# Idle matmuls through a recurrence and a group norm, and one batch element's chain ahead of the other's in two attentions

## The chip, the cores and the metric

The kernel runs on the 8 NeuronCores of one Trainium2 chip, two dies of four cores. Each core computes 2 of the 16 batch elements with its own copy of the program, and no core waits for another. The metric is the device time of one execution in microseconds, that of the slowest core. Three executions of the kernel before took 162.82, 161.95 and 162.61 us, median 162.61.

## The reference

For an image x of 96 channels by 16 by 16 pixels per batch element:

```python
h = conv(x, w_i2s * mask)                      # input part of four gates, all rows
for each of the 16 image rows:                 # one after the other
    s = conv1d(_h, w_s2s) + h[row]
    o, f, i, g = split(sigmoid(s), 4)
    c = f * c + i * g
    _h = o * tanh(c)
x = x + conv1x1(all _h, w_skip * mask) + b_skip
x = x + Av.T @ group_norm(x) @ Ah              # Av, Ah: products of 16 reflections
t = tokens(x)                                  # 256 tokens of 96 channels
for layer in (0, 1):
    t = t + attention(layer_norm(t))           # 6 heads of 16, causal softmax
    t = t + experts(layer_norm(t))             # 4 experts of width 384, the best 2 weighed
```

## The kernel before, in words

The program is written engine by engine. Each engine runs its instructions in the written order, and semaphores alone tie the engines together, so moving a line moves the work in one engine's queue and nowhere else. The work has four stages.

**Recurrence.** 16 rows, the two batch elements side by side in 32 columns. For each row `hidden_gates` (TensorE, L547 and L550) multiplies the hidden state into two PSUM banks, first the gates G and F, then I and O, in 16 instructions (a 4-byte matmul is issued as two). ScalarE takes the sigmoids (L358 for G and F, L362, L364), VectorE multiplies (L1059) and scans (L1062), ScalarE takes the tanh (L366), VectorE writes the new hidden state twice (L1074, L1076), and the next row's matmuls wait for that. Behind the hidden gates `input_gates` (L531, L533) puts the next row's input part into the other banks, off the chain. `beside_gates` gives VectorE side work in each row: reflections (L957, L962), low halves of the weights (L982), maps, statistics.

**Group norm.** TensorE averages over groups with two small matmuls (L639, L642), `mix` (L577) multiplies the transposed image by the spatial map, GpSimd raises to the power of -0.5 (L304), VectorE makes `centred` (L1104) and `mixed` (L1109), and TensorE transposes `mixed` into tokens (L648).

**Attention**, for each batch element b. `transpose_tokens` (L654) turns the normalised tokens, ScalarE rounds them to `xh` (L407), VectorE keeps the rest in `xl` (L1135). `project_qk` (L665, L666, L669) makes queries and keys for three pairs of heads, ScalarE (L416) and VectorE (`split_qk`, L1140) bring them into three parts. `scores` (L695, L698, L704) and `reduce_scores` (L1147) find the largest score of each row, `make_shift` (L1154, L1155) and `transpose_shift` (L713) turn it, `copy_shift` (ScalarE) copies it. `shifted_scores` (L731 to L747) computes the scores again, less that largest one, ScalarE takes the exponentials (L431), `weighted_values` (L756) sums, `copy_pv` (ScalarE L436), `transpose_pv` (L766), `normalise_heads` (VectorE L1160, L1164), `transpose_heads` (L772), `copy_heads` (ScalarE L441), `project_heads` (L778), `add_attention` (VectorE L1171) end it. Then layer norm, a table load for Gelu on ScalarE, and the transposition for the experts (L654 again).

**Experts**, 12 slices per element (L802 to L806, Gelu L448, L821), both elements one after the other. Beside the second element's slices TensorE starts the next layer's attention of element 0.

`keep_warm(at, n)` (L514) issues n matmuls of 128 by 512 with a tile of zeros, `idle`, into a bank that holds nothing needed at that place. Nobody reads them. They stand at the start (6), at the end of the recurrence (1), in the group norm (2) and at nine places of the attentions. The tile is set to zero by VectorE (L942).

## Time and profile before

| | |
|---|---|
| median of 3 executions | 162.61 us |
| the profiled execution | 162.41 us |
| span of its slowest core (7) | 160.6 us |
| spans of all 8 cores | 158.3 to 160.6 us |
| TensorE matmuls busy | 142.1 us, 88% of the span |
| VectorE, ScalarE, GpSimd busy | 58%, 52%, 12% |
| idle matmuls (L514) | 39, 15.8 us busy |

The profile shows one execution. "Busy" of TensorE counts matmuls that overlap and idle matmuls too, so 88% is not the share in which it does needed work. Recurrence, group norm and attention are chains in which each engine waits for the one before it; the two expert stages keep TensorE busy without a break. The chain of waits is 67% TensorE, 19% VectorE, 5% ScalarE. "Granted clock" is the share of TensorE's full clock of 2.4 GHz that the throttle let through, 1.00 or 0.50 (1.2 GHz).

### The profile page before, as it was taken

The page shows a single profiled execution, that of the slowest core. Times are in us where ns is not written, and L with a number is a line of the kernel's source. Part 1 is how long each engine was busy: PE and PEld are TensorE (multiplying, and loading weights), DVE is VectorE, ACT ScalarE, POOL GpSimd, SP SyncE. Part 2 cuts the span into 40 slices and gives each one's busy share as a digit, 9 for nine tenths or more (in the row PEclk, how much of TensorE's full clock was granted, in tenths as well). Part 3 has the DMA queues.
Part 4 walks back from the last instruction along what each step waited for, and adds up shares of the span by engine and source line. Part 5 has one row for each costly group of instructions (what it writes and reads, how often), then busy time and mean ns, then how long its engine had stood idle before and what let it go on. Part 6 is the DMA issues. An engine that isn't in the chain of part 4 may idle for free.

```text
span 160.6 us, 3693 instructions; the slowest of 8 cores (158.3 to 160.6 us)
## 1 busy us (share of the span) xinstructions
PE 142.1 (88%) x1435; PEld 120.3 (75%) x1435; DVE 93.3 (58%) x365; ACT 83.2 (52%) x225; POOL 20.0 (12%) x40
## 2 busy tenths in 40 slices
PE   6657769999793999979999999989999999999992
PEld 4557657988561888756689998978577768999991
DVE  2468777777858399512118858668247341863621
ACT  3234466565581565648045645636761674465541
POOL 7820000000013000000140132000100014013000
PEclk9999999999999699995699999999999999999999
DMA  5999920000000000000000000000000000000001
GB/s 148 210 343 274 342 83 2 4 0 4 0 0 2 0 4 0 0 4 0 0 0 4 0 0 2 4 0 0 2 4 0 0 0 4 0 0 4 0 0 49
DMA packets 1376, 5.99 MB, mean 37 GB/s; under 512 B 176, under 2 KB 400, under 8 KB 1104
## 3 DMA queue, kind: packets, MB, share of 16 engines
q1 hardware_dynamic: 1200, 5.54, 11.4%
q10 hardware_dynamic: 160, 0.23, 0.4%
q8 instruction: 11, 0.18, 0.4%
q14 instruction: 5, 0.04, 0.1%
HBM read 5.57 MB, written 0.20 MB: 36 GB/s over the span
## 4 chain that ended last, share of the span: by engine, by line
PE 67%; DVE 19%; ACT 5%; issue 4%; DMA 2%; DVEq 0%
PE psum L821 11%; PE psum L514 6%; PE psum L802 4%; PE psum L756 4%; PE psum L806 3%; PE psum L803 3%; PE psum L547 3%; DVE i_cell L1062 3%; DMA lstm_w<-in_lstm 2%; PE psum L665 2%; PE psum L747 2%; PE psum L669 2%; PE psum L731 2%; PE psum L740 2%; ACT cell_tanh L366 2%
## 5 line engine op out<-in xcount | busy, mean ns | idle before, releaser
L448 ACT ACTIVATE act_h<-psum,ffn_w 128x256 f32<-128x256 f32 x48 | 22.5, 474 | 18.8 <-PE psum L806 18.8
L821 PE MATMUL psum<-ffn_w,act_h 128*128 128x96 f32 x192 | 27.9, 271 | 0.0
L821 PEld LDWEIGHTS psum<-ffn_w,act_h 128*128 128x128 f32 x192 | 25.0, 191 | 0.1
L802 PE MATMUL psum<-xh,w_high 128*128 128x256 f32 x48 | 17.3, 361 | 0.2
L514 PE MATMUL psum<-idle 128*128 128x512 f32 x39 | 15.8, 530 | 1.5 <-DVE idle L942 1.5
L547 PE MATMUL psum<-hid,lstm_w 112*48 112x32 f32 x120 | 10.4, 270 | 7.1 <-DVE hid L1076 7.0
L547 PEld LDWEIGHTS psum<-hid,lstm_w 112*48 112x48 f32 x120 | 8.6, 184 | 9.7 <-DVE hid L1074 8.4
L310 POOL TENSOR_TENSOR ln_rstd<-ln_var,half_neg 128x2 f32<-128x2 f32 x8 | 5.6, 703 | 70.5 <-DVE ln_var L1124 70.4
L806 PE MATMUL psum<-xl,w_high 128*128 128x256 f32 x48 | 13.8, 288 | 0.0
L416 ACT ACTIVATE neg_high<-psum,const 112x256 fp32r<-112x256 f32 x24 | 9.9, 473 | 7.0 <-PE psum L669 6.9
L803 PE MATMUL psum<-xh,w_low 128*128 128x256 f32 x48 | 13.5, 280 | 0.0
L1147 DVE TENSOR_REDUCE blk_max<-psum 128x6 f32<-128x768 f32 x12 | 11.4, 955 | 3.3 <-PE psum L704 3.1
L431 ACT ACTIVATE probs_T<-psum 128x384 f32<-128x384 f32 x24 | 10.2, 493 | 5.0 <-PE psum L747 5.0
L514 PEld LDWEIGHTS psum<-idle 128*128 128x128 f32 x39 | 8.8, 246 | 3.9 <-DVE idle L942 1.5
L531 PE MATMUL psum<-image,lstm_w 96*48 96x32 f32 x128 | 11.1, 268 | 0.6 <-DVE lstm_w L949 0.6
L1140 DVE TENSOR_TENSOR qk_split<-psum,neg_high 112x512 fp32r<-112x512 f32 x12 | 8.3, 688 | 5.1 <-ACT neg_high L416 5.0
L533 PE MATMUL psum<-image,lstm_w 96*48 96x30 f32 x128 | 11.1, 266 | 0.0
L1226 DVE SCALAR_TENSOR_TENSOR tok<-psum,gate,tok 128x96 f32<-128x96 f32 x28 | 7.6, 312 | 5.7 <-PE psum L821 5.4
L531 PEld LDWEIGHTS psum<-image,lstm_w 96*48 96x48 f32 x128 | 9.7, 194 | 1.3 <-DVE lstm_w L949 1.3
L550 PE MATMUL psum<-hid,lstm_w 112*48 112x32 f32 x120 | 10.5, 268 | 0.0
L802 PEld LDWEIGHTS psum<-xh,w_high 128*128 128x128 f32 x48 | 9.2, 191 | 1.5 <-issue 1.4
L358 ACT ACTIVATE zero_gf<-psum 112x32 f32<-112x32 f32 x16 | 3.2, 199 | 13.3 <-PE psum L550 10.9
(177 smaller groups left out, 330.6 us busy)
## 6 DMA issues: line engine op xcount, KB each, us to landing
ffn_w<-in_ffn SPq DMA_DIRECT2D x2, 1544.0 KB, 16.7
att_w<-in_att SPq DMA_DIRECT2D x2, 432.0 KB, 12.3
const<-in_const SPq DMA_DIRECT2D x1, 761.5 KB, 7.8
lstm_w<-in_lstm SPq DMA_DIRECT2D x1, 252.4 KB, 5.8
lstm_w<-in_lstm SPq DMA_DIRECT2D x1, 252.0 KB, 3.8
image<-in_x ACTq DMA_DIRECT2D x1, 192.0 KB, 4.0
out<-out_sb SPq DMA_DIRECT2D x2, 96.0 KB, 1.7
vecs<-in_vecs ACTq DMA_DIRECT2D x1, 34.0 KB, 5.6
```

The lines of the kernel that those rows point to most:

```text
L431: nc.scalar.activation(probs_T[:, b, h, :], own_bank(b, SCORES[h // 2][h % 2])[:, 0:3 * HALF], ACT.Exp, scale=QK_SCALE[l]).then_inc(exp_do ...
L448: nc.scalar.activation(act_h[:, b, i % 3, :], own_bank(b, HIDDEN[i % 2])[:, 0:T], ACT.Gelu, bias=part(ffn_w[l], FFN_AT, "b1")[:, i:i + 1]) ...
L514: mm(bank[at][:, 0:n], idle[:, 0:HALF], idle[:, 0:n], start=True, stop=True)
L531: mm(gate_out(r, q), wi[:, 1, q, :], x, start=True, stop=False, skip_group_check=True)
L533: last = mm(gate_out(r, q)[:, :, 1:W], wi[:, 0, q, :], x[:, :, 0:W - 1], start=False, stop=False, skip_group_check=True)
L547: mm(gate_out(r, q), ws[:, 1, q, :], hid[:, r, :, 2:W + 2], start=False, stop=False, skip_group_check=True)
L550: last = mm(gate_out(r, q), ws[:, 0, q, :], hid[:, r, :, 0:W], start=False, stop=True, skip_group_check=True)
L802: mm(out, w1_high[l][:, w], xh[:, cols], start=True, stop=False)
L803: mm(out, w1_low[l][:, w], xh[:, cols], start=False, stop=False)
L806: mm(out, w1_high[l][:, w], xl[:, cols], start=False, stop=True).then_inc(h_mm[b], 1)
L821: last = mm(out[:, t, :], act_h[:, b, i % 3, t * HALF:(t + 1) * HALF], part(ffn_w[l], FFN_AT, "w2")[:, i * C:(i + 1) * C], start=False, st ...
L1147: nc.vector.tensor_reduce(blk_max[:, b, 2 * j:2 * j + 2, :], pair, AX.X, ALU.max).then_inc(s_max[b], 1)
```

## The change

Four things change.

1. **Idle matmuls.** Before the first input gates there are 2 of 256 columns and 11 of 512 in place of 6 of 512; the zero tile is set in two halves, and the first two wait for its first half alone. Three follow each of the first two rows' input gates. Then each row of the recurrence ends with 4 (rows 1 to 9) or 3 (rows 10 to 15). After the last skip matmul stand 2 (1 before), after the image's second transposition 2 (none), after the first half of the last mix 1 (none), after the second 5 (2), and 6 before the first token transposition (none). The next layer's start has 3 in place of 6, the second attention 3 in place of 6.
2. **First attention.** In TensorE's order element 0's shifted scores, weighted values and their transpositions stand ahead of element 1's steps; `project_heads` of element 0 comes before the last shifted scores of element 1. ScalarE copies `pv` ahead of element 1's shift and values, and the heads after the second of six exponentials in place of the fourth.
3. **Second attention.** Scores of element 1 are taken between the two weighted values of element 0. VectorE normalises element 0's heads before the last reduction of element 1, and TensorE transposes and projects them before element 1's shifted scores.
4. **Tokens of layer 2.** VectorE's gate arithmetic is cut in `ranks` and `weights`, and `split_tokens` comes between them. The third split of queries and keys comes before the first reduction. Element 1's tokens are transposed with fewer idle matmuls ahead, and ScalarE rounds them after the fourth of element 0's six exponentials.

```diff
@@ scalar @@
                     for h in range(NH):
                         exp(l, 0, h)
+                    copy_pv(l, 0)
+                    copy_shift(l, 1)
                     copy_v(l, 1)
-                    copy_shift(l, 1)
-                    copy_pv(l, 0)
...
+                    copy_heads(l, 0)
                     copy_shift(l, 1)
-                    copy_heads(l, 0)
                 for h in range(NH):
                     exp(l, 1, h)
-                    if l == 0 and h == 3:
+                    if l == 0 and h == 1:
                         copy_heads(l, 0)
...
                         exp(l + 1, 0, h)
-                    round_tokens(2 * l + 2, 1)
+                        if h == 3:
+                            round_tokens(2 * l + 2, 1)
@@ tensor @@
             for r in range(2):
-                keep_warm(gf_bank(r), 1)
-            keep_warm(7, 4)
+                keep_warm(gf_bank(r), 1, T)
+            pe.wait_ge(idle_set, 2)
+            keep_warm(7, 11)
             pe.wait_ge(masked_w, 1)
             pe.wait_ge(x_loaded, 16)
             input_gates(0)
+            keep_warm(7, 3)
             input_gates(1)
+            keep_warm(7, 3)
...
+                if r < 10:
+                    keep_warm(7, 4)
+                elif r < 15:
+                    keep_warm(5, 3)
+                else:
+                    keep_warm(gf_bank(14), 3)
             skip(len(SKIP_ROWS) - 1)
-            keep_warm(2, 1)
+            keep_warm(2, 2)
             pe.wait_ge(skip_add, len(SKIP_ROWS))
             transpose_image(1)
-
+            keep_warm(3, 2)
             pe.wait_ge(gn_step, 1)
...
             mix(1, 0)
+            keep_warm(3, 1)
             pe.wait_ge(gn_step, 3)
...
             mix(1, 1)
-            keep_warm(3, 2)
+            keep_warm(3, 5)
...
+            keep_warm(3, 6)
             transpose_tokens(0, 0)
...
                     shifted_scores(l + 1, 0, 1)
-                    keep_warm(NBANKS + HIDDEN[1], 3)
+                    keep_warm(NBANKS + HIDDEN[1], 2)
                     shifted_scores(l + 1, 0, 2)
-                    keep_warm(NBANKS + HIDDEN[1], 3)
                     transpose_tokens(2 * l + 2, 1)
+                    keep_warm(NBANKS + HIDDEN[1], 1)
@@ vector @@
-            nc.vector.memset(idle[:].bitcast(F32), 0.0).then_inc(idle_set, 1)
+            for columns in (slice(0, T), slice(T, 2 * T)):
+                nc.vector.memset(idle[:, columns].bitcast(F32), 0.0).then_inc(idle_set, 1)
...
-                    for j in range(NJ):
-                        reduce_scores(l, 1, j)
+                    reduce_scores(l, 1, 0)
+                    reduce_scores(l, 1, 1)
+                    normalise_heads(l, 0)
+                    reduce_scores(l, 1, 2)
                     make_shift(l, 1)
-                    normalise_heads(l, 0)
...
-                weights[1]()
+                ranks[1]()
                 if l + 1 < LAYERS:
                     split_tokens(first + 2, 0)
+                weights[1]()
...
                     split_qk(l + 1, 0, 1)
+                    split_qk(l + 1, 0, 2)
                     reduce_scores(l + 1, 0, 0)
-                    split_qk(l + 1, 0, 2)
```

TensorE's order in one row of the recurrence, from the hidden gates (L547, L550) over the next row's input gates (L531, L533) to the next hidden gates. Before:

```order
L547 MATMUL psum<-hid,lstm_w 48x32 x2
L550 MATMUL psum<-hid,lstm_w 48x32 x2
L547 MATMUL psum<-hid,lstm_w 48x32 x2
L550 MATMUL psum<-hid,lstm_w 48x32 x2
L531 MATMUL psum<-image,lstm_w 48x32 x2
L533 MATMUL psum<-image,lstm_w 48x2x15 x2
L531 MATMUL psum<-image,lstm_w 48x32 x2
L533 MATMUL psum<-image,lstm_w 48x2x15 x2
L547 MATMUL psum<-hid,lstm_w 48x32 x2
```

After (the same helpers stand one line lower, the idle matmuls at L515):

```order
L548 MATMUL psum<-hid,lstm_w 48x32 x2
L551 MATMUL psum<-hid,lstm_w 48x32 x2
L548 MATMUL psum<-hid,lstm_w 48x32 x2
L551 MATMUL psum<-hid,lstm_w 48x32 x2
L532 MATMUL psum<-image,lstm_w 48x32 x2
L534 MATMUL psum<-image,lstm_w 48x2x15 x2
L532 MATMUL psum<-image,lstm_w 48x32 x2
L534 MATMUL psum<-image,lstm_w 48x2x15 x2
L515 MATMUL psum<-idle 128x512 x4
L548 MATMUL psum<-hid,lstm_w 48x32 x2
```

Four idle matmuls now stand between the input gates and the next row's hidden gates.

TensorE's order in the first attention, from the first weighted values of element 0 to the transposition of its sums (L766). Before:

```order
L756 MATMUL psum<-probs_T,vals 32x256 x3
L756 MATMUL psum<-probs_T,vals 32x128 x3
L678 MATMUL psum<-qkv_high,xh 128x96
L679 MATMUL psum<-qkv_low,xh 128x96
L680 MATMUL psum<-qkv_high,xl 128x96
L678 MATMUL psum<-qkv_high,xh 128x96
L679 MATMUL psum<-qkv_low,xh 128x96
L680 MATMUL psum<-qkv_high,xl 128x96
L756 MATMUL psum<-probs_T,vals 32x256 x3
L756 MATMUL psum<-probs_T,vals 32x128 x3
L713 MATMUL psum<-const,shift 128x128 x3
L766 MATMUL psum<-const,pv_sb 128x96 x4
```

After (weighted values L767, shift L724, values of element 1 L689 to L691, sums L777):

```order
L767 MATMUL psum<-probs_T,vals 32x256 x3
L767 MATMUL psum<-probs_T,vals 32x128 x3
L767 MATMUL psum<-probs_T,vals 32x256 x3
L767 MATMUL psum<-probs_T,vals 32x128 x3
L724 MATMUL psum<-const,shift 128x128 x3
L689 MATMUL psum<-qkv_high,xh 128x96
L690 MATMUL psum<-qkv_low,xh 128x96
L691 MATMUL psum<-qkv_high,xl 128x96
L689 MATMUL psum<-qkv_high,xh 128x96
L690 MATMUL psum<-qkv_low,xh 128x96
L691 MATMUL psum<-qkv_high,xl 128x96
L777 MATMUL psum<-const,pv_sb 128x96 x4
```

The second weighted values of element 0 moved ahead of element 1's projected values and shift.

TensorE's order in the second attention, from element 1's last projected values to the projection of element 0's heads (L778). Before:

```order
L680 MATMUL psum<-qkv_high,xl 128x96
L514 MATMUL psum<-idle 128x512 x2
L713 MATMUL psum<-const,shift 128x128 x3
L772 MATMUL psum<-const,heads 96x128 x2
L731 MATMUL psum<-qk_split 128x256 x2
L733 MATMUL psum<-qk_split 128x128 x2
L740 MATMUL psum<-mask_t,mask_a 128x2x64 x4
L747 MATMUL psum<-shift_T,neg_sel 128x384 x2
L731 MATMUL psum<-qk_split 128x256 x2
L733 MATMUL psum<-qk_split 128x128 x2
L740 MATMUL psum<-mask_t,mask_a 128x2x64 x4
L747 MATMUL psum<-shift_T,neg_sel 128x384 x2
L778 MATMUL psum<-att_w,heads_T 128x96 x2
```

After (heads L783, shift L724, projection L789):

```order
L691 MATMUL psum<-qkv_high,xl 128x96
L783 MATMUL psum<-const,heads 96x128 x2
L515 MATMUL psum<-idle 128x512 x2
L724 MATMUL psum<-const,shift 128x128 x3
L789 MATMUL psum<-att_w,heads_T 128x96 x2
L742 MATMUL psum<-qk_split 128x256 x2
L744 MATMUL psum<-qk_split 128x128 x2
```

The heads' transposition moved ahead of two idle matmuls and of element 1's shift, and their projection ahead of all shifted scores of element 1.

## Rows read from the trace of the kernel before

**Rows 1.** The page's first line, then one of the cores' spans.

```profile
span 160.6 us, 3693 instructions; the slowest of 8 cores (158.3 to 160.6 us)
...
core 4: 159.6 us, clock 1.000
```

**Rows 2.** Idle matmuls alone in a window, core 2 (busy, count, granted clock, DMA).

```profile
43.00:46.00 3.00, 0.77 (x1) 0.50 0.00 0
```

**Rows 3.** The same window, core 4.

```profile
43.00:46.00 3.00, 0.77 (x1) 1.00 0.00 0
```

**Rows 4.** Recurrence rows 1 and 2 of core 2, timeline (start, duration, instruction).

```profile
7.19 0.28 PE L547 MATMUL psum<-hid,lstm_w 112*48 112x32 f32 x4 [1.24 <-DVE hid L1076]
...
7.60 0.20 ACT L358 ACTIVATE zero_gf<-psum 112x32 f32<-112x32 f32 x1 [1.00 <-PE psum L550]
...
9.25 0.37 PE L547 MATMUL psum<-hid,lstm_w 112*48 112x32 f32 x4 [1.15 <-DVE hid L1076]
...
9.82 0.20 ACT L358 ACTIVATE zero_gf<-psum 112x32 f32<-112x32 f32 x1 [1.16 <-PE psum L550]
```

**Rows 5.** Core 2, all engines in two windows, PEclk behind POOL.

```profile
5.00:8.00 3.00, 1.72 (x64) 1.63 (x64) 1.66 (x6) 1.16 (x7) 2.45 (x8) 1.00 0.95 262
9.00:12.00 3.00, 1.65 (x37) 1.57 (x38) 2.21 (x10) 0.81 (x4) 0.86 (x2) 0.50 1.08 338
```

**Rows 6.** Start of core 4, TensorE timeline.

```profile
1.45 2.93 PE L514 MATMUL psum<-idle 128*128 128x512 f32 x6 [1.45 <-DVE idle L942]
5.21 0.37 PE L531 MATMUL psum<-image,lstm_w 96*48 96x32 f32 x4 [0.83 <-DVE lstm_w L949]
```

**Rows 7.** Recurrence row 14 of core 4, timeline of ScalarE and VectorE.

```profile
39.05 0.20 ACT L358 ACTIVATE zero_gf<-psum 112x32 f32<-112x32 f32 x1 [0.51 <-PE psum L550]
...
39.87 0.19 DVE L1059 TENSOR_TENSOR i_kept<-zero_gf,i_cell 48x32 f32<-48x32 f32 x1
```

**Rows 8.** Who waited for whom in core 4 (us in total, times, longest).

```profile
DVE i_kept L1059 <- ACT zero_gf L358: 2.5, 7, 0.9
```

**Rows 9.** Group norm of core 4, timeline of TensorE, VectorE.

```profile
46.48 0.37 PE L642 MATMUL psum<-gn_square,const 96*96 96x2 f32 x2
...
47.89 0.47 DVE L1104 SCALAR_TENSOR_TENSOR centred<-mix_ones,gn_neg_mean,psum 96x256 f32<-96x256 f32 x1 [0.46 <-PE psum L577]
```

**Rows 10.** First projections of core 4, timeline of TensorE.

```profile
53.80 0.41 PE L666 MATMUL psum<-xh,qkv_low 128*112 128x256 f32 x1
...
58.74 0.28 PE L666 MATMUL psum<-xh,qkv_low 128*112 128x256 f32 x1
```

**Rows 11.** First query and key splits of core 4, timeline of VectorE.

```profile
55.98 0.69 DVE L1140 TENSOR_TENSOR qk_split<-psum,neg_high 112x512 fp32r<-112x512 f32 x1 [1.71 <-ACT neg_high L416]
...
58.54 0.69 DVE L1140 TENSOR_TENSOR qk_split<-psum,neg_high 112x512 fp32r<-112x512 f32 x1 [0.59 <-ACT neg_high L416]
```

**Rows 12.** First attention of core 4, timeline of TensorE.

```profile
71.56 0.55 PE L766 MATMUL psum<-const,pv_sb 96*128 96x96 f32 x4 [1.06 <-ACT pv_sb L436]
...
74.92 0.69 PE L778 MATMUL psum<-att_w,heads_T 97*128 97x96 f32 x4
...
76.32 1.89 PE L514 MATMUL psum<-idle 128*128 128x512 f32 x7
78.37 0.43 PE L654 MATMUL psum<-const,ln_x 128*96 128x128 f32 x2 [0.17 <-DVE ln_x L1129]
```

**Rows 13.** End of the first expert layer of core 4, timeline of TensorE.

```profile
106.24 0.33 PE L695 MATMUL psum<-qk_split 48*128 48x128 f32 x2 [0.68 <-DVE qk_split L1140]
```

**Rows 14.** Second attention of core 4, timeline of TensorE and VectorE.

```profile
114.75 0.38 PE L654 MATMUL psum<-const,ln_x 128*96 128x128 f32 x2
...
126.81 0.69 PE L778 MATMUL psum<-att_w,heads_T 97*128 97x96 f32 x4
...
130.75 0.38 PE L654 MATMUL psum<-const,ln_x 128*96 128x128 f32 x2
...
124.27 0.23 DVE L1160 RECIPROCAL den<-psum 128x12 f32<-128x12 f32 x1
```

25 lines of the change are left out of this document (13 added, 12 removed).

## Prediction

> **What bounds the kernel now.** I read the cores' spans first. The slowest core has 160.6 us, core 4 has 159.6 [rows 1]. Core 7 is the slowest only because its clock fell in the first attention; I make the sum on core 4. The execution took 162.41 us, 1.8 above its slowest span, and 0.2 under the median of 162.61, so span + 1.8 is the time to compare.
>
> Then the granted clock, and the reader must not take its 1.00 at face value. One idle matmul at 43 to 46 us takes 0.77 us in core 2, whose record says 0.50 [rows 2], and the same 0.77 in core 4, whose record says 1.00 [rows 3]. No change of clock is recorded in core 4 before that point; the durations say 1.2 GHz. The projections agree: L666 takes 0.41 us at 53.8 and 0.28 at 58.7 [rows 10]. So core 4 runs at 1.2 GHz from the start to about 58 us, over the whole recurrence, the group norm and the first projections. Core 2 shows the other level: from 5 to 8 us it is granted 1.00, later 0.50 [rows 5]. What 2.4 GHz is worth in a row of the recurrence stands there side by side: from the first hidden matmul to the first sigmoid 7.60 - 7.19 = 0.41 us at 2.4 GHz, 9.82 - 9.25 = 0.57 at 1.2 [rows 4].
>
> Last the timeline of the attentions. In both, TensorE works for element 1 while element 0's chain waits, and then fills the wait for element 0's tokens with seven idle matmuls [rows 12, 14]. The expert stages are TensorE without a break; nothing in the change touches them.
>
> **The change part by part**, on core 4.
>
> *Start.* The six idle matmuls begin at 1.45 and last 2.93 us; the first input gate follows at 5.21, after a wait for weights [rows 6]. One costs (2.93 - 0.77) / 5 = 0.43 us at 1.2 GHz. Seven at 2.4 GHz take 1.89 [rows 12]; the first is some 0.5 of that, so 0.23 each. Now 12 times 0.43 = 5.2 us stand ahead of the first gate, from 1.2 on: until 6.4 if the clock does not rise before, 5.1 if it rises at 3.8. When it rises, two places tell: core 4 worked densely from 53.5 on and had 0.28 at 58.7 [rows 10]; core 2, after the same six idle matmuls, was up by 5 us, and core 4 was not [rows 5, 6]. So the cores will rise at different moments between some 4 and 6.5 us, and the slowest of eight meets the late end. I take the gate at 6.35, +1.15, and 0.1 for the three idle matmuls between the first two rows, which fill 0.7 of a row that leaves TensorE 1.4: +1.2 (bounds 0 and +2.5, the latter if all six of those run at 1.2 GHz too).
>
> *Recurrence.* Each row adds four (later three) idle matmuls, 0.93 us at 2.4 GHz. The 32 gate instructions before them take about 0.72 there (0.09 per four, 0.16 at 1.2 GHz), so TensorE is free 1.65 us after the row's start, and the next row starts after 9.25 - 7.19 = 2.06 us [rows 4]. Hidden with 0.4 to spare; at 1.2 GHz it would be 1.28 + 1.72 = 3.0, not hidden. The gain of a row, 0.16, counts only where VectorE waits for the sigmoid, and that is so in 7 of the 16 rows [rows 8]. In row 14 the sigmoid starts at 39.05 and VectorE takes it up at 39.87, 0.8 later, being busy with side work [rows 7]: gain zero. 7 x 0.16 = 1.1, and row 12, whose maps wait for a matmul of the row before, some 0.2: -1.3 (bounds -0.8 and 15 x 0.16 = -2.4).
>
> The Trainium skill has a rule against this term ("TensorE: Matmul & The Clock Gate", LDWEIGHTS): a weight load takes its columns divided by 1.2 GHz, with no word of the array's clock. By that rule 48 columns are 40 ns at either level, and the gates would not come closer together; the term would be near zero and the time 154.3. Here the trace disagrees: the row's four instructions with their loads take 0.28 in place of 0.37, and the eight of G and F with their latency 0.41 in place of 0.57 [rows 4].
>
> *Group norm and layer norm.* The second small matmul takes 0.37 and VectorE then waits 0.46 for the last mix [rows 9]. A mix instruction of 256 columns streams 0.43 at 1.2 GHz, so the mix gives back about 0.35; then GpSimd's power is the bound. The two small matmuls, the skip matmul and three transpositions give about 0.15 each. 0.35 + 6 x 0.15 = -1.2 (bounds -0.4 and -2). The added 2, 1, 5 and 6 idle matmuls (0.2 to 1.4 us each group) stand where TensorE waits: the five for 1.1 us between the mix and `mixed`, the six over the whole layer norm, some 2.5 us. If the clock were low they would cost 1 to 2 us.
>
> *First projections.* The first three splits start at 55.98 and 58.54 (first and third), 1.28 apart, which is six products of 0.21 [rows 11]. At 2.4 GHz six products take 0.7 and ScalarE's pair sets the pace, about 0.75. 2 x 0.53 = 1.1, the first split 0.6 sooner, and 0.3 from the fourth, behind them: -2.0 (bounds -1.1 and -2.4).
>
> *First attention.* Element 0's sums are transposed at 71.56, after 1.06 us of idle TensorE [rows 12]. In front of them stood six products for element 1 (0.8) and two scores blocks, and in ScalarE's queue two copies of element 1 ahead of `copy_pv`. With shifted scores first, the exponentials run about 0.6 sooner; with the second weighted values straight behind the first and the copy first in its queue, I work the transposition out at 70.1, 1.4 sooner. The heads' transposition then no longer stands behind two shifted blocks (0.65 each), nor the projection behind the third and behind two further exponentials: projection at 72.6 in place of 74.92 [rows 12], 2.3 sooner. From there add, layer norm and power are unchanged. What is late next: the weighted values of element 1 and seven idle matmuls would end at 76.1, ScalarE's table load at 76.1 too, the tokens at 76.05, against 78.37 now. -2.2 (bounds 0, if one of these binds from the start, and -3).
>
> *Layer 2's tokens.* The third split goes ahead of a reduction; TensorE sat idle 0.68 for it [rows 13]: -0.65 along the chain. Then three idle matmuls and one block fewer ahead of element 1's tokens: they are turned at 112.9 in place of 114.75 [rows 14], projections 1.8 sooner. Two of six exponentials now stand behind the rounding; they gain 0.4 all the same.
>
> *Second attention.* Starting 1.8 sooner, with scores between the weighted values, the heads are normalised before the last reduction, 120.0 in place of 124.27 (1.8 from the start, two reductions of near 1 us and their waits from the order). Projection at 122.3 in place of 126.81. Then element 1's shifted scores and exponentials, which had run beside it, are what is late: they began 2.5 sooner, the table load ends at 127.6, and the tokens are turned at 127.6 in place of 130.75 [rows 14]. -3.2 for this part and the one before (bounds -0.6 and -4.4). Here, too, seven idle matmuls lie beside the table load and cost nothing more.
>
> Gate arithmetic behind `split_tokens` moves five instructions of 0.2; the gates are wanted only when the first expert's sum is ready. Zero.
>
> Sum: 159.6 + 1.2 - 1.3 - 1.2 - 2.0 - 2.2 - 3.2 = 150.9, time 152.7. The eight cores meet the rise at different moments, the late one sets the metric; I put 0.3 on top: **153.0 us**.
>
> **The rivals.**
>
> *The attentions give half.* Each reorder was worked out as if only the named queues bind; one more wait (the shared PSUM bank of heads and shift, the table load, the second copy) takes part of it back. Half of 5.4 is 2.7: 155.7. For it: these are the longest chains of the sum, with three engines taking turns. Against it: TensorE has the slack, 9 idle matmuls and 1.06 us idle in the first alone.
>
> *More than that.* The clock rises early in all cores and the reflections' rows gain too: 151.
>
> *The idle matmuls give nothing*, the start costs 1.2, and only the order of the attentions counts: 162.4 + 1.2 - 5.4 = 158.2. Against it: rows 4.
>
> *Slower: the clock stays at 1.2 GHz, or falls back in the recurrence.* Then every row is set by TensorE, 3.0 us in place of 2.35 on average over rows 1 to 9, 6 us; rows 10 to 15 with 1.28 + 1.29 + side work 0.7 = 3.3 in place of 2.5, 4 us; start 2.5; group norm 2. Together +14.5 - 5.4: 171. It decides as soon as about half of the rows run so. For it: core 2 fell back to 0.50 by 9 us [rows 5]. Against it: core 2 had only 32 small matmuls in a row then, and now has four of 512 columns beside them, the same kind that had brought it up.
>
> *The change does not do what it says*: the lists of the order show the moved rows, so only the clock can fail, which is the rival above.
>
> **How the numbers follow.** Forecast 0.52, half 0.22, more 0.11, nothing from the idle matmuls 0.08, slower 0.04, and 0.03 for a partial fall of the clock that eats the gain. A measurement of this kernel tells 0.5% (0.8 us) from no change. Faster 0.93, within 0.03, slower 0.04. The range of 8 in 10 reaches from 150.8, below which only the better part of "more" lies, to 157.5, above "half" with the bounds of the start; it leaves out the last three cases and 0.03 more.
>
> **What would show it.** L358's first start near 6.9 in the slow cores and a scatter of 1.3 us between cores; 0.41 from the first hidden matmul to the sigmoid in rows 2 to 15; row periods of 2.06 but 2.4 to 2.8 where VectorE is busy; an idle matmul of 0.63 or less at the group norm; splits 0.75 apart; the first attention's tokens 2.2, the second's 5.4 sooner relative to the first splits. Wrong it would be if hidden matmuls start more than 0.2 us behind the hidden state, or if the tokens of either attention wait for idle matmuls.

## The result, and the profile after

The changed kernel took 153.75 us in the median (153.17 to 154.19), the kernel before 162.72 (161.95 to 162.89) beside it: ratio 0.9455, interval 0.9412 to 0.9499. The prediction was 153.0, range 150.8 to 157.5. The profiled execution took 153.77 us. The page of the changed kernel, its first line, the granted clock in tenths, the shares of the chain and the idle matmuls' group:

```profile
span 152.0 us, 3843 instructions; the slowest of 8 cores (150.6 to 152.0 us)
...
PEclk9999999999999999999999999999999999999998
...
PE 73%; DVE 16%; ACT 5%; issue 3%; POOL 0%; DVEq 0%
...
L515 PE MATMUL psum<-idle 128*128 128x512 f32 (+1 forms) x113 | 36.5, 446 | 1.2 <-DVE idle L954 1.2
```

The record shows the clock at its upper level in all slices but the last; for the time before a core's first recorded rise its 1.00 can't be taken at face value, as in [rows 2, 3]. In core 3, whose page this is, the rise is recorded at 7.29 us; ahead of it four gate instructions took 0.38 us, behind it 0.28. After its rise no core falls before its last microseconds. The idle matmuls are now the largest group, 36.5 us, and 13% of the chain of the slowest core. The cores' spans, core and us:

```profile
core 3: 152.0 us, clock 0.996
core 4: 150.6 us, clock 1.000
```

They answer to [rows 1]: core 4 159.6 before, 150.6 now. The slowest is core 3, whose clock rose last (the others between 4.25 and 5.84 us after the span's start).

Core 4's timeline after, start and duration in us: the idle matmuls of the start and the first gate, row 2 of the recurrence, row 14 of the recurrence, then (from the view of waits: total, times, longest) VectorE's waits for the sigmoid:

```profile
1.19 4.56 PE L515 MATMUL psum<-idle 128*128 128x256 f32 x13 [1.19 <-DVE idle L954]
...
5.68 0.28 PE L532 MATMUL psum<-image,lstm_w 96*48 96x32 f32 x4
...
10.50 0.28 PE L548 MATMUL psum<-hid,lstm_w 112*48 112x32 f32 x4
...
10.91 0.20 ACT L358 ACTIVATE zero_gf<-psum 112x32 f32<-112x32 f32 x1 [0.99 <-PE psum L551]
...
37.90 0.20 ACT L358 ACTIVATE zero_gf<-psum 112x32 f32<-112x32 f32 x1 [0.34 <-PE psum L551]
...
38.88 0.19 DVE L1071 TENSOR_TENSOR i_kept<-zero_gf,i_cell 48x32 f32<-48x32 f32 x1
```

```profile
DVE i_kept L1071 <- ACT zero_gf L358: 1.5, 2, 0.8
```

Beside [rows 6] the first gate is 0.47 later. From the hidden matmul to the sigmoid 10.91 - 10.50 = 0.41, the same as core 2's short stretch at 2.4 GHz in [rows 4]; this holds in all rows. In row 14 VectorE takes the sigmoid up 0.98 later (0.82 in [rows 7]). Where 7 rows waited for the sigmoid, 2.5 us in all [rows 8], 2 do now, 1.5 us in all.

Group norm, first splits and a product between them, core 4:

```profile
45.46 0.91 DVE L1116 SCALAR_TENSOR_TENSOR centred<-mix_ones,gn_neg_mean,psum 96x256 f32<-96x256 f32 x2
...
52.82 1.42 DVE L1152 TENSOR_TENSOR qk_split<-psum,neg_high 112x512 fp32r<-112x512 f32 x2 [0.89 <-ACT neg_high L416]
...
54.47 0.28 PE L677 MATMUL psum<-xh,qkv_low 128*112 128x256 f32 x1
...
54.48 0.69 DVE L1152 TENSOR_TENSOR qk_split<-psum,neg_high 112x512 fp32r<-112x512 f32 x1 [0.24 <-ACT neg_high L416]
```

The 0.46 that VectorE waited inside `centred` [rows 9] is gone: two instructions in 0.91 without a break. The product takes 0.28 where it took 0.41 [rows 10]; first and third split are 1.66 apart in place of 2.56 [rows 11].

First attention of core 4 (projection of the heads, seven idle matmuls, table load, layer norm's output, its transposition, its rounding), then the second:

```profile
65.78 0.53 PE L777 MATMUL psum<-const,pv_sb 96*128 96x96 f32 x4
...
68.37 0.69 PE L789 MATMUL psum<-att_w,heads_T 97*128 97x96 f32 x4
...
70.58 1.90 PE L515 MATMUL psum<-idle 128*128 128x512 f32 x7
70.80 1.28 ACT L334 ACT_TABLE_LOAD   x1
71.20 0.57 DVE L1141 TENSOR_SCALAR ln_x<-tok,ln_mv,ln_rstd 128x96 f32<-128x96 f32 x2 [0.81 <-POOL ln_rstd L310]
...
72.32 0.38 PE L665 MATMUL psum<-const,ln_x 128*96 128x128 f32 x2
...
72.74 0.38 ACT L407 ACTIVATE xh<-psum 96x256 fp32r<-96x256 f32 x1 [0.45 <-PE psum L665]
```

```profile
115.99 0.58 PE L789 MATMUL psum<-att_w,heads_T 97*128 97x96 f32 x4
...
118.72 0.57 DVE L1141 TENSOR_SCALAR ln_x<-tok,ln_mv,ln_rstd 128x96 f32<-128x96 f32 x2 [0.81 <-POOL ln_rstd L310]
...
120.06 1.88 PE L515 MATMUL psum<-idle 128*128 128x512 f32 x7
120.24 1.28 ACT L334 ACT_TABLE_LOAD   x1
...
121.77 0.38 PE L665 MATMUL psum<-const,ln_x 128*96 128x128 f32 x2
...
122.19 0.38 ACT L407 ACTIVATE xh<-psum 96x256 fp32r<-96x256 f32 x1 [0.46 <-PE psum L665]
```

They answer to [rows 12, 14]: the sums are transposed at 65.78 (71.56), the heads projected at 68.37 (74.92) and 115.99 (126.81), the tokens turned at 72.32 (78.37) and 121.77 (130.75). Core 4's way, by stretch ("the first shift" is VectorE's first copy for `make_shift`):

| stretch, core 4 | before | after | gain | forecast |
|---|---|---|---|---|
| start to row 1's hidden matmuls | 7.68 | 8.43 | +0.75 | +1.2 |
| to the last row's scan | 35.03 | 33.29 | -1.74 | -1.3 |
| to layer 1's first product | 10.77 | 9.10 | -1.67 | -1.2 |
| to the first shift | 9.36 | 7.77 | -1.59 | -2.0 |
| to the first expert product | 16.52 | 14.67 | -1.85 | -2.2 |
| to the last Gelu of layer 1 | 28.13 | 27.04 | -1.09 | in the next |
| to the first exponential of layer 2 | 4.21 | 4.21 | 0 | in the next |
| to layer 2's first expert product | 19.99 | 18.21 | -1.78 | -3.2 for three |
| to the output's last copy | 25.45 | 25.44 | 0 | 0 |

The gains sum to -8.97; the span went from 159.6 to 150.6. Up to the first shift they are -4.25, where the forecast's four terms make -3.3; from there on -4.72, where its two make -5.4.

### The profile page after: what moved, and what is told of

Read it like the earlier page. It is cut to its first block, busy times and chain, and to the rows that moved or that the text cites. A ratio compares the mean times of both kernels' runs of the same rounds, so it can differ in the third digit from the quotient of the medians.

```text
span 152.0 us, 3843 instructions; the slowest of 8 cores (150.6 to 152.0 us)
## 1 busy us (share of the span) xinstructions
PE 142.6 (94%) x1509; PEld 117.9 (78%) x1509; DVE 92.9 (61%) x366; ACT 82.3 (54%) x225; POOL 19.9 (13%) x40
## 4 chain that ended last, share of the span: by engine, by line
PE 73%; DVE 16%; ACT 5%; issue 3%; POOL 0%; DVEq 0%
PE psum L832 13%; PE psum L515 13%; PE psum L813 5%; PE psum L767 4%; PE psum L817 4%; PE psum L814 4%; DVE i_cell L1074 2%; PE psum L742 2%; PE psum L676 2%; PE psum L680 2%; PE psum L758 2%; ACT cell_tanh L366 2%; PE psum L706 2%; PE psum L751 2%; DVE i_kept L1071 2%
## 5 line engine op out<-in xcount | busy, mean ns | idle before, releaser
L515 PE MATMUL psum<-idle 128*128 128x512 f32 (+1 forms) x113 | 36.5, 446 | 1.2 <-DVE idle L954 1.2
L515 PEld LDWEIGHTS psum<-idle 128*128 128x128 f32 x113 | 20.7, 205 | 5.0 <-DVE idle L954 1.2
L548 PEld LDWEIGHTS psum<-hid,lstm_w 112*48 112x48 f32 x120 | 5.6, 123 | 8.0 <-DVE hid L1086 6.9
L817 PEld LDWEIGHTS psum<-xl,w_high 128*128 128x128 f32 x48 | 9.0, 188 | 0.3
L814 PEld LDWEIGHTS psum<-xh,w_low 128*128 128x128 f32 x48 | 9.2, 191 | 0.0
L316 POOL TENSOR_TENSOR g_exp<-euler,g_diff 128x8 f32<-128x8 f32 x4 | 6.5, 1636 | 19.3 <-DVE g_diff L1203 19.3
L548 PE MATMUL psum<-hid,lstm_w 112*48 112x32 f32 x120 | 6.9, 212 | 2.2 <-DVE hid L1088 2.0
L366 ACT ACTIVATE cell_tanh<-i_cell 48x32 f32<-48x32 f32 x16 | 3.6, 227 | 7.5 <-DVE i_cell L1074 7.5
```

Source lines behind the costliest of these rows:

```text
L515: mm(bank[at][:, 0:n], idle[:, 0:HALF], idle[:, 0:n], start=True, stop=True)
L548: mm(gate_out(r, q), ws[:, 1, q, :], hid[:, r, :, 2:W + 2], start=False, stop=False, skip_group_check=True)
L814: mm(out, w1_low[l][:, w], xh[:, cols], start=False, stop=False)
L817: mm(out, w1_high[l][:, w], xl[:, cols], start=False, stop=True).then_inc(h_mm[b], 1)
```

## The experiments

The theory: idle matmuls and orders bring two separate sums, about 3.3 us (before the attentions) and 5.4 us (from there on). The main rivals: the idle matmuls bring nothing; the clock does not hold. The times below are medians of several executions with the kernel before on the same chip (162.5 to 163.4).

### The two halves apart

One kernel has only the change's idle matmuls of start, recurrence, group norm and layer norm. Both attentions and layer 2's tokens keep the order and the idle matmuls of the kernel before. Some of the edit's lines, against the kernel before:

```diff
-            keep_warm(7, 4)
+            keep_warm(7, 11)
...
+            keep_warm(7, 3)
             input_gates(1)
+            keep_warm(7, 3)
...
+                if r < 10:
+                    keep_warm(7, 4)
+                elif r < 15:
+                    keep_warm(5, 3)
...
+            keep_warm(3, 6)
             transpose_tokens(0, 0)
```

> Idle matmuls of the changed kernel (start, recurrence, group norm, layer norm) with the old order of both attentions and of layer 2's tokens. Reading of the two traces on core 4: the row of the last scan comes 1.0 us sooner, from there to the first layer's first product 1.7, from there to the first shift 1.6, together 4.3; the rest of the gain lies in the attentions. Theory (idle matmuls bring only what lies before the attentions): 162.7 - 4.3 = 158.4, and 158.0 to 159.4 is taken for it; the prediction's own sum had -3.3 here, 159.4. Rival 1 (the idle matmuls give nothing and cost the start): 163 to 164. Rival 2 (they also speed the attentions, since before them the clock was low at times in some cores): below 157.5.

Measured 160.49 us, ratio 0.988 (0.9811 to 0.9949): neither the 158.4 nor the rivals. The cores tell why:

```profile
core 3: 159.3 us, clock 0.979
core 4: 156.4 us, clock 1.000
```

```profile
68.00:70.00 2.00, 1.42 (x20) 1.30 (x20) 0.66 (x3) 0.54 (x3) 0.00 (x0) 1.00 0.00 0
72.00:74.00 2.00, 2.00 (x11) 1.27 (x12) 0.32 (x1) 1.43 (x3) 0.00 (x0) 0.50 0.03 8
```

The second fence has two stretches of core 3: us, busy time of PE, PEld, DVE, ACT and POOL, then the granted clock. Six cores have 156.2 to 156.4; core 4 has 3.2 less than before. Cores 3 and 5 fell to 0.50 in the first attention, for 6.83 us (70.96 to 77.79 in core 3). Core 3's first expert product came at 78.94, core 4's at 76.12. The slowest core is the time, and all four executions had such cores. The kernel before had the same fall in one core, core 7, 72.47 to 79.30.

The other kernel has only the orders: the attentions and layer 2's tokens are as changed, everything ahead of them is as before. Some of the edit's lines, against the changed kernel:

```diff
-            keep_warm(7, 11)
+            keep_warm(7, 4)
...
-                if r < 10:
-                    keep_warm(7, 4)
-                elif r < 15:
-                    keep_warm(5, 3)
...
-            keep_warm(3, 6)
             transpose_tokens(0, 0)
```

> The new order of both attentions and of layer 2's tokens, with the old, few idle matmuls in start, recurrence and group norm. Theory (the two parts add): 153.8 + 4.3 = 158.1, 157.4 to 158.6; the prediction's own sum had -5.4 here, 157.3. Rival (the orders pay only at the high clock, or hide part of what the idle matmuls bring): the two parts alone give together clearly less than 9 us; this one would come out at 159 or above.

Measured 157.43 us, ratio 0.9685 (0.961 to 0.9759), as the forecast's own sum said (157.3). Core 4 has 154.2: 159.6 - 5.4. So on an undisturbed core the halves nearly add: 3.2 + 5.4 = 8.6 of 9.0. That they look like the forecast's 3.3 and 5.4 is partly chance. With the orders alone core 4 gained 4.5 from the first shift on (94.30 to 89.77 us); the rest of its 5.4 is a start 0.49 and first projections 0.37 sooner, neither of which the orders touch. With the idle matmuls alone its clock rose at 6.75 us, not at 4.54, and row 1 began at 9.40, not at 8.43: that is why it shows 3.2 where the changed kernel has 4.25. In the times the halves do not add: 2.0 + 5.1 = 7.1 of 9.0. What is missing are the falls, which the new order took away from the kernel with idle matmuls.

### Does the first attention's order make the fall?

```diff
-                    shifted_scores(l, 0, 1)
-                    scores(l, 1, 1)
...
-                    weighted_values(l, 0, 1)
-                    transpose_shift(l, 1)
-                    project_v(l, 1)
+                    scores(l, 1, 1)
+                    shifted_scores(l, 0, 1)
...
+                    project_v(l, 1)
+                    weighted_values(l, 0, 1)
+                    transpose_shift(l, 1)
                     transpose_pv(l, 0)
```

(and so on, with ScalarE's queue: the first attention in its old order, all else changed)

> The changed kernel with the first attention in its old order; the second and layer 2's tokens stay new. With the old order throughout, two cores fell to 0.50 in the first attention (70.5 to 77.8 us) and lost 2.8 us there. Theory (the old first attention leaves TensorE idle enough for a fall, whatever follows): undisturbed cores 16.5 us from the first shift to the first expert product against 14.7, +1.8; one or two cores fall between 66 and 78 us, another +2.5: 157 to 158.5. Rival (the falls of that run were chance, or belong to the old second attention): no fall, 155.2 to 155.9.

Measured 157.47 us, ratio 0.9658 (0.9589 to 0.9728). Cores 0, 2, 4 and 5 fell at 70.0 to 70.3 us for 6.83 us, the other four did not. From the first shift to the first expert product a core that fell needed 19.10 (core 4), one that did not 16.51 (core 1), against 14.67 in the changed kernel: +1.84 for the order, another 2.6 for the fall. Core 4, the transposition of the sums with the idle time ahead of it, and the stretch of the fall in the columns as above:

```profile
67.76 0.47 PE L777 MATMUL psum<-const,pv_sb 96*128 96x96 f32 x3 [1.06 <-ACT pv_sb L436]
```

```profile
70.00:72.00 2.00, 1.94 (x14) 1.52 (x12) 0.00 (x0) 1.40 (x5) 0.00 (x0) 0.56 0.00 0
```

All eight cores idle the same 1.06 us there. Next, that idle time is filled, and nothing else changed:

```diff
                     weighted_values(l, 0, 1)
                     transpose_shift(l, 1)
+                    keep_warm(HIDDEN[0], 4)
                     transpose_pv(l, 0)
```

> The run with the first attention in its old order, and four idle matmuls (1.07 us at 2.4 GHz) where TensorE stood idle 1.06 us ahead of transposing element 0's sums. In that run four of eight cores fell to 0.50 at 70.0 to 70.3 us, for 6.83 us, and needed 19.1 us from the first shift to the first expert product, the others 16.5. Theory (the fall comes from TensorE's idle stretch, and the old order costs 1.85 us more by itself): no core falls, 16.5 us in all, 155.3 to 155.9. Rival (the fall comes from the time since the rise or from the kind of products, not from the idle stretch): one to four cores fall as before, 157 to 158. A second rival (the idle matmuls end late and push the transposition): 16.8 us or more and no fall.

Measured 155.59 us (155.40 to 155.74), ratio 0.9557 (0.9488 to 0.9625). No core falls before its last microseconds; 16.49 us from the first shift to the first expert product in core 4. The fillers end before the sums are there, and the transposition waits no longer than before:

```profile
66.17 1.17 PE L515 MATMUL psum<-idle 128*128 128x512 f32 x4
67.47 0.55 PE L777 MATMUL psum<-const,pv_sb 96*128 96x96 f32 x4
```

So the falls came from TensorE's idle stretch: with it some cores fell in each of four executions, filled no core fell in four. That is the cause shown; why four cores fall and four do not is not: the four that fell had risen first here (5.11 to 5.46 us; the others 5.93 to 7.41), but with the idle matmuls alone cores that rose at 5.63 and 6.11 fell, and such at 5.95 and 6.08 did not. The Trainium skill ("TensorE: Matmul & The Clock Gate", A second HAM failure mode: psum-queue depth-cycling) tells of a kernel in which TensorE's short idle times between groups of matmuls come so often that the clock swings between its two levels. These two runs agree in kind; here one such stretch, of 1.06 us, made the difference.

### Layer 2

The second attention in its old order:

```diff
                     weighted_values(l, 0, 0)
-                    scores(l, 1, 0)
                     weighted_values(l, 0, 1)
+                    scores(l, 1, 0)
+                    keep_warm(HIDDEN[0], 3)
...
-                    normalise_heads(l, 0)
-                    reduce_scores(l, 1, 2)
                     make_shift(l, 1)
+                    normalise_heads(l, 0)
```

> The changed kernel with the second attention in its old order (layer 2's tokens still sooner). The old order took 19.96 us from the first exponential to layer 2's first expert product (twice measured, 19.99 and 19.96), the new one 18.21 and 18.23. The prediction gave the two parts of layer 2 together 3.2 and did not split them; by its chain 1.8 would be the tokens', 1.4 this one's. Theory (the order of the attention itself is worth the whole 1.8, the tokens' part is small): 155.5. Rival (most lies in the tokens of layer 2, coming sooner): 154.2 or less.

Measured 154.97 us, ratio 0.952 (0.9457 to 0.9582). On core 4, 18.97 us from the first exponential to layer 2's first expert product, against 18.21: 0.76, less than half of the 1.8; neither the 155.5 of the theory nor the 154.2 of the rival. The time shows 1.2 more than the changed kernel's, so part of it is not the order's. In the profiled execution, the slowest of the four (155.76), core 7 was last with 153.9: its TensorE stood still for 1.98 us in the middle of row 6's input gates, from 18.5 us on, for a reason that the profile does not show. Its clock did not fall there. Layer 2's tokens as before, all else changed:

```diff
                     shifted_scores(l + 1, 0, 1)
-                    keep_warm(NBANKS + HIDDEN[1], 2)
+                    keep_warm(NBANKS + HIDDEN[1], 3)
                     shifted_scores(l + 1, 0, 2)
+                    keep_warm(NBANKS + HIDDEN[1], 3)
                     transpose_tokens(2 * l + 2, 1)
...
-                    split_qk(l + 1, 0, 2)
                     reduce_scores(l + 1, 0, 0)
+                    split_qk(l + 1, 0, 2)
```

> The changed kernel with the old handling of layer 2's tokens (third split behind the first reduction, three and three idle matmuls, rounding behind all six exponentials, gate arithmetic ahead of the split). The sixth of a second that the traces show between layer 1's last Gelu and the first exponential is the same before and after (4.22 and 4.21), so the third split ahead of the reduction gained nothing there; from layer 1's first expert product to its last Gelu 28.13 became 27.04. Theory (this part is worth 0.65 + 1.1 of the prediction's 3.2, by fewer idle matmuls and the sooner tokens): 155.0 to 155.6. Rival (the chain through element 1's tokens is slack, since the second attention waits for something else): 153.6 to 154.2.

("The sixth of a second" there is a slip of the pen: the 4.2 us between the last Gelu and the first exponential are meant.) Measured 155.96 us, ratio 0.9574 (0.9498 to 0.965), a little above the theory's 155.0 to 155.6; one of the five executions, the profiled one, took 162.66 because core 5's clock fell in the recurrence (see below). On core 4, 28.14 us from the first expert product to the last Gelu of layer 1 against 27.04, and 19.22 against 18.21 for the stretch after: 1.1 + 1.0 = 2.1. The wait of [rows 13] is back, the same 0.68 us:

```profile
101.35 0.33 PE L705 MATMUL psum<-qk_split 48*128 48x128 f32 x2 [0.68 <-DVE qk_split L1151]
```

It sits in the expert stage, ahead of element 0's scores of layer 2, which is why the stretch from the last Gelu to the exponential (4.21 in both) shows nothing of it. Together 2.1 and 0.76 make the 2.87 of the table. The largest part of layer 2's gain is that its tokens come sooner, not the order of its attention.

### The seven idle matmuls ahead of the tokens

```diff
                 weighted_values(l, 1, 0)
-                keep_warm(HIDDEN[1], 7)
+                keep_warm(HIDDEN[1], 2)
                 transpose_tokens(2 * l + 1, 0)
```

> The changed kernel with two idle matmuls in place of seven ahead of each layer's transposition of element 0's tokens. Theory (they have come onto the path): in layer 1 ln_x is done at 71.77 and turned at 72.10, ScalarE is free for the copy at 72.29 in place of 72.70; in layer 2 ScalarE is free at 121.73, and the copy started at 122.19: -0.4 and -0.45, 152.9. Rival 1 (the prediction's: they lie beside the table load and cost nothing): 153.6 to 153.9. Rival 2 (they hold the clock; without them it falls ahead of the experts): each layer's first expert products at 1.2 GHz for some us, 155 or more.

Measured 152.71 us (152.38 to 152.81), ratio 0.9396 (0.9336 to 0.9455). Core 4, transposition and rounding of layer 1's tokens:

```profile
72.47 0.42 PE L665 MATMUL psum<-const,ln_x 128*96 128x128 f32 x2 [0.50 <-DVE ln_x L1141]
...
72.93 0.38 ACT L407 ACTIVATE xh<-psum 96x256 fp32r<-96x256 f32 x1
```

The transposition no longer stands behind idle matmuls, and the rounding starts when ScalarE has its table. The theory had forecast 152.9, the prediction's view 153.6 to 153.9. First shift to first expert product 14.21 in place of 14.67, layer 2's stretch 17.65 in place of 18.21. No core fell.

In layer 2 the tokens were ready at 118.93 + 0.57 = 119.50 there, and waited for element 1's exponentials and for the table load. The next kernel passes them through ahead of both:

```diff
-                load_table(2 * l + 2, ACT.Gelu)
+                if l == 0:
+                    load_table(2 * l + 2, ACT.Gelu)
                 round_tokens(2 * l + 1, 0)
+                if l == 1:
+                    load_table(2 * l + 2, ACT.Gelu)
...
-                weighted_values(l, 1, 0)
-                keep_warm(HIDDEN[1], 7)
+                if l == 0:
+                    weighted_values(l, 1, 0)
+                    keep_warm(HIDDEN[1], 2)
                 transpose_tokens(2 * l + 1, 0)
+                if l == 1:
+                    weighted_values(l, 1, 0)
```

> Two idle matmuls ahead of layer 1's tokens as in the run before, and in layer 2 the tokens of element 0 turned ahead of element 1's weighted values, and their rounding ahead of the table load in ScalarE's queue. In the changed kernel ln_x is done at 119.29 there, but turned at 121.55 and rounded at 122.19. Theory: rounded right behind the exponentials at 120.2, table load from 120.6 to 122.1, first Gelu at 122.1 in place of 123.19 (the run with two idle matmuls): 151.3 to 151.8 against its 152.7. Rival (TensorE is the bound of the expert stage from its first product, and that comes 1.6 sooner): 151.1. Rival (TensorE, idle while the Gelu waits for its table, falls to 1.2 GHz): over 153.

Measured 151.24 us (150.94 to 152.13), ratio 0.9292 (0.9229 to 0.9355): the fastest kernel of the study, all eight cores 148.4 to 149.1, between the theory (151.3 to 151.8) and the first rival (151.1). Core 4 (transposition, rounding, table load, first Gelu of layer 2):

```profile
119.67 0.42 PE L668 MATMUL psum<-const,ln_x 128*96 128x128 f32 x2
...
120.43 0.38 ACT L407 ACTIVATE xh<-psum 96x256 fp32r<-96x256 f32 x1
...
120.83 1.28 ACT L334 ACT_TABLE_LOAD   x1
...
122.23 0.45 ACT L448 ACTIVATE act_h<-psum,ffn_w 128x256 f32<-128x256 f32 x1
```

The table load now runs beside TensorE's first expert products.

### What holds the clock, and ways to lose it

Without the idle matmuls behind the rows:

```diff
-                if r < 10:
-                    keep_warm(7, 4)
-                elif r < 15:
-                    keep_warm(5, 3)
-                else:
-                    keep_warm(gf_bank(14), 3)
```

> The changed kernel without the idle matmuls behind each row of the recurrence; those of the start and of the group norm stay. Theory (the small matmuls of the rows alone do not hold the clock): granted clock back to 0.50 before row 3, 0.57 from the first hidden matmul to the sigmoid in the later rows, recurrence some 1.5 to 2 us longer than in the changed kernel; if the group norm's idle matmuls lift it only late, 1 to 2 us more there and in the projections: 155.5 to 157.5. Rival (once risen, it stays, so that the row's idle matmuls do nothing): clock 1.00 throughout, 153.4 to 153.8.

Measured 157.36 us (157.28 to 157.72), ratio 0.969 (0.9629 to 0.9751). All cores fell between 11.0 and 14.8 us and rose again between 48.5 and 51.2. Core 4, a row and the group norm's stretch:

```profile
19.99 0.38 PE L548 MATMUL psum<-hid,lstm_w 112*48 112x32 f32 x4 [0.74 <-DVE hid L1082]
...
20.56 0.20 ACT L358 ACTIVATE zero_gf<-psum 112x32 f32<-112x32 f32 x1 [1.16 <-PE psum L551]
```

```profile
44.00:48.00 4.00, 3.97 (x13) 3.19 (x14) 1.74 (x11) 3.19 (x13) 0.00 (x0) 0.50 0.00 0
```

It is 0.57 again. The last scan came at 43.09 in place of 41.72; +1.1 of this lies in the recurrence, the rest is a later start. From there to `mixed` 6.92 in place of 4.71, +2.2, and 1.3 more than in the kernel before: the group norm's idle matmuls, run at 1.2 GHz, stand on the path, as the forecast's price for a low clock said (1 to 2 us).

The remaining three start from the fastest kernel. Two idle matmuls a row:

```diff
-                    keep_warm(7, 4)
+                    keep_warm(7, 2)
...
-                    keep_warm(5, 3)
+                    keep_warm(5, 2)
```

> The version with element 0's tokens first (151.24), with two in place of four or three idle matmuls behind each row of the recurrence. Without any, the clock fell at 11 to 15 us and came back at 49 to 51, which cost 1.4 us in the recurrence and 2.2 in the group norm. Theory (two of 512 columns, 0.47 us of a row of 2.06, with the gates' 0.7, hold it): 1.00 throughout, 151.0 to 151.4, since the four were hidden already. Rival (they do not hold it in every core): falls in some cores between 10 and 45 us, 152.5 to 155.

Measured 160.49 us (159.42 to 161.46, eight executions); no ratio is given, since each was slowed by cores that had fallen. That is neither the theory's 151.0 to 151.4 nor the rival's 152.5 to 155, but worse. Four of the eight cores of the profiled execution kept the clock and have 148.2 to 149.3 us; core 5 fell late (43.8 to 47.2, span 150.5), and cores 1, 6 and 7 fell at 16 to 21 us and did not rise for 31 to 38 us: 157.4 to 158.3. Seven in place of eleven at the start:

```diff
-            keep_warm(7, 11)
+            keep_warm(7, 7)
```

> The version with element 0's tokens first (151.24), with seven in place of eleven idle matmuls ahead of the first input gate. The eleven end at 5.7 to 6.6, the weights are there at 5.2 (the kernel before started its gates there). Theory (the rise comes some time after TensorE's first work, with whatever fills it, and the six idle matmuls between the first gates keep it filled): first gate 0.5 to 1.0 sooner in the slow cores, idle matmuls of the first two rows partly at 1.2 GHz: 150.7 to 151.1. Rival (with fewer in one piece the rise comes 2 us or more later, and the first rows run at 1.2 GHz with their idle matmuls not hidden): 151.8 or more. Rival (the first two rows wait for the hidden state's zeroing and its weights anyway): 151.2.

Measured 156.21 to 171.37 us, median 160.69. Six cores of the profiled execution have 147.9 to 149.1. Core 6 rose at 23.88 us (154.7), core 2 at 64.18:

```profile
core 2: 169.6 us, clock 1.000
```

```profile
13.56 0.38 PE L551 MATMUL psum<-hid,lstm_w 112*48 112x32 f32 x4
...
14.15 0.20 ACT L358 ACTIVATE zero_gf<-psum 112x32 f32<-112x32 f32 x1 [2.36 <-PE psum L554]
...
14.99 2.08 PE L518 MATMUL psum<-idle 128*128 128x512 f32 x4
...
17.00 0.38 PE L551 MATMUL psum<-hid,lstm_w 112*48 112x32 f32 x4
```

This is the slower rival of the prediction, as a measured row: gates 14.99 - 13.56 = 1.43, four idle matmuls until 17.00, period 3.44. The hidden state is ready at 12.23 and the hidden matmuls start at 13.56, behind idle matmuls. Its clock column says 1.000 for the whole core; the durations up to 64 us say 1.2 GHz, as in [rows 2, 3]. Last, eleven at the start but none around the second row's gates:

```diff
             input_gates(0)
-            keep_warm(7, 3)
             input_gates(1)
-            keep_warm(7, 3)
```

> The version with element 0's tokens first (151.24), eleven idle matmuls ahead of the first gate as there, but none of the three and three around the second row's input gates. In the runs so far with eleven, some core's rise was recorded as late as 7.0 to 7.4 us, behind the first gates (5.7 to 6.8); with seven in place of eleven one core did not rise before 64 us and one not before 24. Theory (in a core whose rise is due behind the eleven, the matmuls that follow decide whether it comes; small gates do not bring it): in most runs some core misses the rise and runs rows of 3.4 us, 155 or more. Rival 1 (the eleven suffice, the row's own four bring up the rest): the hidden gates of row 1 start up to 1.0 sooner where they waited for the second three, and the time is 150.7 to 151.1. Rival 2 (no change in the slowest core, whose first scan waits for other things): 151.2.

Measured 155.23 to 162.06 us, median 160.59. All eight cores rose (4.75 to 7.41); in five TensorE idled ahead of the first hidden gates and the clock fell again at 8.5 to 10.2. Core 0, the first hidden matmuls, then a stretch behind them:

```profile
8.59 0.28 PE L551 MATMUL psum<-hid,lstm_w 112*48 112x32 f32 x4 [1.51 <-DVE hid L1092]
```

```profile
11.00:14.00 3.00, 3.00 (x36) 2.19 (x36) 1.23 (x7) 0.81 (x4) 0.86 (x2) 0.50 0.95 277
```

Two of the five were up again at 12, three at 23 to 24 us (spans 153.2 to 153.5); until then their rows took 3.1 to 3.8. All eight cores idled there, the five that fell for 1.48 to 1.61 us, the three that did not for 1.11 to 1.32. So the six between the gates bridge this idle time, and the theory behind this run held in its outcome but not in its place: the rise was not missed, it was lost.

The changed kernel's own rows are not proof against it either. In the run with layer 2's tokens as before, whose start and recurrence are the changed kernel's, core 5's TensorE stood still at the same place, in the middle of row 6's input gates, again for no reason that the profile shows:

```profile
20.63 0.19 PE L531 MATMUL psum<-image,lstm_w 96*48 96x32 f32 x1 [1.44 <-issue]
```

Its clock fell at 20.71 us and came back at 34.37, with four idle matmuls behind each row all the while; the rows behind the standstill took 3.4 to 3.8 us, and the core's span was 160.9 against 152.8 to 154.0 for the others. In the 32 other executions of kernels with this start and these rows no core's mean granted clock was that low (0.957 there, 0.967 the next).

## Why the prediction was right, and where it was not

**The sum.** -8.7 forecast, -8.97 measured on the same core. This is closer than its parts: every term was off by 0.3 to 0.5, the part before the first shift was 0.95 too small (3.3 forecast, 4.25 measured), the part behind it 0.7 too large (5.4, 4.7), and the two errors cancel.

**Start**, +1.2: +0.75 on core 4, +1.23 as the mean over the cores, +1.09 for the slowest (8.56 to 9.65). Scatter as forecast, 1.28 us. The three between the gates, put at 0.1, cost core 3 more: its row 1 starts 0.85 behind the hidden state. That is past the 0.2 which the prediction named as a sign of being wrong. Yet without them the clock is lost in some cores, as the run without them shows.

**Recurrence**, -1.3: -1.74. Idle matmuls hidden, 0.41 in every row. The scans of rows 4, 5, 9, 10, 14 and 15 did not come closer together, as forecast; rows 1 (from its hidden matmuls on), 2, 6 to 8 and 11 gave 0.13 to 0.17 each; row 13 gave 0.10, and rows 3 and 12 gave 0.37 and 0.31 and are most of what the term missed. The Trainium skill's rule on weight loads ("TensorE: Matmul & The Clock Gate", LDWEIGHTS), which stood against this term, would have made it near zero; the rows go against it: four gate instructions with their loads take 0.28 to 0.29 at the high clock, 0.38 at the low.

**Group norm and layer norm**, -1.2: -1.67. Up to the first `mixed` it gave 0.87 (5.58 to 4.71), near what the forecast had for the mix and the small matmuls. Behind it 0.80: the two transpositions on the chain gave 0.2 each where 0.15 was put, and the first normalised tokens began 0.37 sooner after their statistics, which no term had and no run explains. **First projections**, -2.0: -1.59; the splits are 0.83 apart, not 0.75, and the fourth gave 0.2, not 0.3.

**First attention**, -2.2: projection 2.30 sooner than the front alone brings (4.25), as forecast (2.3); tokens 6.05 - 4.25 = 1.80 sooner (2.2); first expert product 1.85. **The step that failed** is that "seven idle matmuls would end at 76.1, ScalarE's table load at 76.1 too", and so cost nothing, said for both attentions. The prediction itself named tokens that wait for idle matmuls as a sign of being wrong, and in both attentions they did. They cost 1.0 us together (152.71 against 153.75), about half in each: the layer norm's output was there at 71.77, its transposition stood behind them until they ended, and the rounding began 0.45 after ScalarE was free. A filler that ends with the event it waits for, to within the accuracy of the sum, has even chances of being late.

**Layer 2**, -3.2: -2.87 for both parts, but split otherwise than the text had it: the tokens 2.1 (1.1 of it in the expert stage, where the split was put at 0.65; no run has the split alone), the order of the attention 0.76 in place of 1.4. Its projection did come 4.7 sooner relative to layer 1's first expert product (forecast 4.5); element 1's exponentials and the table load, named as what is late next, kept the rest.

**From span to time.** 0.3 on top of core 4 was too little: the slowest core has 1.4 more than core 4, which happened to be one of the two fastest. The other terms, 0.3 better in sum, covered part of it.

**The falls** of the clock in the first attention were seen in core 7 and treated as a disturbance. They belong to the old order, showed in every execution once the front ran at 2.4 GHz (160.04 at the least, where undisturbed cores would have made 158.1), and 1.8 of the 9.0 us appear only with idle matmuls and new order together. The forecast did not have this term; it came out right without it only because core 7's fall cost the kernel before one microsecond beyond core 4.

**The slower rival** did not come, and its price was too low: 171 forecast, 171.37 once measured, but with a much faster rest; core 2 lost 21 us, not 14.5, since rows of 3.4 to 4.1 us (not 3.0 and 3.3) lasted to the end of the recurrence. The reason given against it, that the row's idle matmuls are of the kind that brings the clock up, is half the truth: with them it stayed up but for one core in one execution (without them no core kept it, with two a row some did not), yet at 1.2 GHz the same ones did not lift it for more than 50 us in core 2. That 0.04 was not refuted by this kernel's four executions; with four or six idle matmuls fewer at the start, or with two a row, a fallen or late core was the usual case.

## What to carry to other kernels

Idle matmuls pay where they fill TensorE's waits ahead of latency-bound small matmuls, and waits left open beside them matter too: the 1.06 us in the first attention cost a fall in some of the cores, and one core of eight is enough to set the time. Take the fillers from where the next real work is already late (two were as good as seven ahead of the tokens), and look at all cores' clocks, not at one core or the mean. Where the time was well above the forecast here while some core stood at it, single cores had been lost to a clock fall or a standstill; their rows told which.

## What was not expected of the hardware

A low clock feeds itself here: at 1.2 GHz the same four idle matmuls take 2.0 us in place of 0.9, are no longer hidden, and a row takes 3.4 us or more in place of 2.06 to 2.8 while TensorE is busy nearly all the time; in one core that lasted until 64 us.

A VectorE instruction of two inputs that starts while GpSimd squares the reflections ends with it, or just behind it. Core 4 after, GpSimd's and VectorE's instruction, then VectorE's next of the same shape:

```profile
7.16 0.60 POOL L293 TENSOR_TENSOR refl_square<-vecs 32x256 f32<-32x256 f32 x1 [0.17 <-DMA vecs<-in_vecs]
...
7.28 0.53 DVE L1086 TENSOR_TENSOR hid<-out_gate,cell_tanh 48x32 f32<-48x32 f32 x1 [0.30 <-ACT cell_tanh L366]
...
7.84 0.19 DVE L1088 TENSOR_TENSOR hid<-out_gate,cell_tanh 48x32 f32<-48x32 f32 x1
```

7.28 + 0.53 = 7.81, where 0.19 is usual, and 7.16 + 0.60 = 7.76. In the kernel with two idle matmuls ahead of the tokens one such instruction, started at 7.00, took 0.64; it stood ahead of core 4's first scan, which began at 7.75 behind a first gate at 6.28, where core 1's began at 7.10 behind a gate at 6.08. The Trainium skill ("SBUF — State Buffer", SBUF: two separate sides) says that VectorE with two SBUF inputs and a GpSimd operation that reads SBUF take one pair of ports in turn, each for its whole instruction; by that rule it would wait just so, and the trace agrees.
